# A fused sequence block on one core: edge terms one sample ahead, graph queries on ACT, reordered stages

## The edit

The reductions of the adjacency of the next sample are done near the end of DVE's list (`G:adj`, now for the sample that follows); only the first sample's are done in its own phase (`G:adj0`). The bias and scale of the queries move from DVE to ACT, in the form scale x q + (scale x bias). All lists are new; ACT's has one `T:exp` and one `T:gelu` (activation tables) in a steady phase instead of two of each. The lists of `BEGIN` and `END` are changed likewise and are left out here.

```diff
 ORDER = {
     "PE": '''
-        F:low1 A:v F:low2 L:n2 F:low3 F:low4 A:m0 A:m1 F:sum L:n2b A:m2 A:m3 F:self A:m4 A:x0
-        L:lq A:m5 A:m6 F:gq0 F:gk A:m7 L:lk A:x1 A:e0 A:e1 F:gq1 F:gkt A:e2 A:e3 A:p0 A:e4 F:s0 A:e5 A:p1 A:e6 L:lv
-        A:e7 A:p2 A:p3 L:lkt A:ot F:s1 L:lqt A:yt A:wo F:t0 L:lc A:n1 F:t1 L:ly A:n1b F:pv A:h0 A:h1 F:n0 A:h2 A:h3
-        F:n0b A:w2a0 F:q L:n3b F:k A:w2a1 A:w2b0 A:w2b1 L:lo
+        F:low1 L:n2 F:low2 A:v F:low3 F:low4 A:m0 A:m1 L:n2b F:sum A:m2 F:self A:m3 A:m4 L:lq A:x0 A:m5 F:gq0 A:m6
+        F:gk A:m7 F:gq1 A:x1 A:e0 A:e1 L:lk A:e2 F:gkt A:e3 A:p0 F:s0 A:e4 A:e5 A:p1 L:lv A:e6 A:e7 F:s1 A:p2 A:p3
+        L:lkt A:ot L:lqt F:t0 A:yt L:lc A:wo F:t1 A:n1 F:pv A:n1b L:ly F:n0 A:h0 A:h1 F:n0b A:h2 F:q L:n3b F:k A:h3
+        A:w2a0 A:w2a1 A:w2b0 A:w2b1 L:lo
     "DVE": '''
-        F:low1 A:v L:n2 F:low3 L:n2b F:low4 A:m0 A:m1 A:m2 F:sum A:m3 F:self A:m4 A:x0 L:lq A:m5 A:m6 A:m7 F:gq0 A:x1
-        F:gv L:lk F:gq1 F:gk G:adj F:s0 L:lv L:ls F:r0 A:ot F:s1 A:wo F:r1 L:lc A:n1 A:n1b L:ly L:n3b F:pv F:n0 F:n0b
-        F:q F:rq F:k S:cq S:rk S:ck L:tanh A:w2b L:lo
+        F:low1 L:n2 A:v F:low3 L:n2b F:low4 A:m0 A:m1 A:m2 F:sum A:m3 F:self A:m4 A:x0 A:m5 A:m6 A:m7 L:lq A:x1 F:gv
+        F:gk L:lk F:s0 L:lv F:r0 F:s1 A:ot F:r1 L:ls A:wo A:n1 L:lc A:n1b F:pv F:n0 F:n0b L:ly L:n3b F:q F:rq F:k S:cq
+        S:rk G:adj S:ck L:tanh A:w2b L:lo
     "ACT": '''
-        F:low2 T:exp L:n2 L:n2b F:gk A:e0 A:e1 L:lq A:e2 A:e3 L:lk A:e4 A:p1 A:e5 A:e6 A:e7 F:s0 A:p3 L:lkt A:yt L:lqt
-        F:s1 F:t0 A:n1 F:t1 A:n1b L:ly T:gelu A:h0 A:h1 T:exp F:n0 F:n0b T:gelu A:h2 A:h3 F:q L:n3b F:rq F:k L:tanh
-        S:rk
+        F:low2 T:exp L:n2 L:n2b F:gq0 F:gk A:e0 L:lq A:e1 F:gq1 A:e2 A:e3 L:lk A:e4 A:p1 A:e5 F:s0 A:e6 A:e7 A:p3
+        L:lkt F:s1 L:lqt A:yt F:t0 F:t1 A:n1 A:n1b F:n0 F:n0b L:ly T:gelu A:h0 A:h1 F:q A:h2 F:rq F:k L:n3b L:tanh
+        A:h3 S:rk
     "SP": '''
-        N:x A:neg0 A:neg1 S:stack L:store N:adj
+        A:neg0 N:adj N:x A:neg1 S:stack L:store
...
-        act_gat = progress("act_gat", "kt e0 e1 t0 t1")
+        act_gat = progress("act_gat", "q0 kt q1 e0 e1 t0 t1")
...
+            def gat_query(it, s, d, q):
+                if d == 0 and begun(it, s):
+                    act.wait_ge(*pre_dve.at("gbq"))
+                act.wait_ge(*pe_gat.at(s, it, f"q{d}"))
+                for m in range(C):
+                    k = d * C + m
+                    last = act.activation(q[:, m, :], FB[:, 1, m * T:(m + 1) * T], ACT.Identity,
+                                          bias=vec("gbq")[:, k:k + 1], scale=float(DH) ** -0.5)
+                last.then_inc(*act_gat.inc(f"q{d}"))
...
-            def gat_adj(it, s):
+            def edges(it, s):
...
+            def first_edges(it, s):
+                if begun(it, s):
+                    edges(it, s)
+
+            def next_edges(it, s):
+                if s == 0:
+                    edges(it, 1)
+                elif it < PAIRS - 1:
+                    edges(it + 1, 0)
...
-            def gat_query(it, s, d, q):
-                dve.wait_ge(*pe_gat.at(s, it, f"q{d}"))
-                for m in range(C):
-                    k = d * C + m
-                    last = dve.tensor_scalar(q[:, m, :], FB[:, 1, m * T:(m + 1) * T], vec("gbq")[:, k:k + 1],
-                                             float(DH) ** -0.5, ALU.add, ALU.mult)
-                last.then_inc(*dve_gat.inc(f"q{d}"))
```

More of the change, by code:

```diff
@@ L40 @@
     "PE": '''
[L41 to L45, removed]
+        F:low1 F:low2 K:b_low2 A:v F:low3 F:low4 F:sum F:self A:m0 A:m1 K:b_n2 A:m2 F:gq0 A:m3 A:m4 A:x0 A:m5 F:gk
+        A:m6 A:m7 F:gq1 F:gkt A:x1 A:e0 A:e1 F:s0 A:e2 A:e3 K:b_low3 A:p0 A:e4 A:e5 K:b_low4 A:p1 F:s1 A:e6 A:e7
+        K:b_n2b A:p2 A:p3 K:b_self A:ot M:mod F:t0 K:b_lq A:yt K:b_gq0 M:modT K:b_lk K:b_gv A:wo K:b_s0 K:b_lv F:t1
+        K:b_lkt A:n1 F:pv A:n1b K:b_s1 F:n0 K:b_lqt K:b_t0 A:h0 A:h1 F:n0b K:b_lc K:b_t1 A:h2 F:q F:k K:b_ly A:h3
+        A:w2a0 A:w2a1 A:w2b0 K:b_pv K:b_n3b A:w2b1 K:b_n0 K:b_lo K:b_n0b K:b_q
     '''.split(),
     "DVE": '''
-        F:low1 A:v F:low3 F:low4 G:adj F:sum F:self A:m0 A:m1 F:gq0 A:m2 A:m3 A:m4 A:x0 A:m5 A:m6 A:m7 F:gv F:gq1 A:x1
-        F:gk F:s0 F:r0 F:s1 A:ot F:r1 A:wo A:n1 A:n1b M:mod F:pv F:n0 F:n0b F:q F:rq F:k S:cq S:rk S:ck A:w2b
+        F:low1 A:v F:low3 F:low4 F:sum F:self A:m0 A:m1 A:m2 A:m3 G:adj0 A:m4 A:x0 A:m5 F:gv A:m6 A:m7 F:gk A:x1 F:s0
+        F:r0 F:s1 A:ot F:r1 A:wo A:n1 M:mod A:n1b F:pv F:n0 F:n0b G:adj F:q F:rq F:k S:cq S:rk S:ck A:w2b
     '''.split(),
     "ACT": '''
-        T:gelu F:low2 F:gk T:exp A:e0 A:e1 A:e2 A:e3 A:e4 A:p1 A:e5 M:mod F:s0 A:e6 A:e7 A:p3 F:s1 A:yt F:t0 F:t1 A:n1
-        A:n1b F:n0 F:n0b T:gelu A:h0 A:h1 F:q F:rq A:h2 F:k A:h3 S:rk
+        T:gelu F:low2 F:gq0 F:gk F:gq1 T:exp A:e0 A:e1 A:e2 A:e3 A:e4 F:s0 A:p1 A:e5 M:mod A:e6 A:e7 A:p3 F:s1 A:yt
+        F:t0 F:t1 A:n1 A:n1b F:n0 T:gelu A:h0 A:h1 F:n0b F:q F:rq A:h2 F:k A:h3 S:rk
     '''.split(),
     "POOL": '''
-        F:low F:parq A:para A:xb1 G:r0 G:r1 A:xb2 F:parf
+        A:para F:low F:parq A:xb1 G:r0 G:r1 A:xb2 F:parf
     '''.split(),
     "SP": '''
-        A:neg0 N:x N:adj A:neg1 S:stack
+        N:adj A:neg0 N:x A:neg1 S:stack
     '''.split(),
@@ L64 @@
     "PE": '''
-        F:low1 A:v F:low2 L:n2 F:low3 F:low4 A:m0 A:m1 F:sum L:n2b A:m2 A:m3 F:self A:m4 A:x0
-        L:lq A:m5 A:m6 F:gq0 F:gk A:m7 L:lk A:x1 A:e0 A:e1 F:gq1 F:gkt A:e2 A:e3 A:p0 A:e4 F:s0 A:e5 A:p1 A:e6 L:lv
-        A:e7 A:p2 A:p3 L:lkt A:ot F:s1 L:lqt A:yt A:wo F:t0 L:lc A:n1 F:t1 L:ly A:n1b F:pv A:h0 A:h1 F:n0 A:h2 A:h3
-        F:n0b A:w2a0 F:q L:n3b F:k A:w2a1 A:w2b0 A:w2b1 L:lo
+        F:low1 L:n2 F:low2 A:v F:low3 F:low4 A:m0 A:m1 L:n2b F:sum A:m2 F:self A:m3 A:m4 L:lq A:x0 A:m5 F:gq0 A:m6
+        F:gk A:m7 F:gq1 A:x1 A:e0 A:e1 L:lk A:e2 F:gkt A:e3 A:p0 F:s0 A:e4 A:e5 A:p1 L:lv A:e6 A:e7 F:s1 A:p2 A:p3
+        L:lkt A:ot L:lqt F:t0 A:yt L:lc A:wo F:t1 A:n1 F:pv A:n1b L:ly F:n0 A:h0 A:h1 F:n0b A:h2 F:q L:n3b F:k A:h3
+        A:w2a0 A:w2a1 A:w2b0 A:w2b1 L:lo
     '''.split(),
     "DVE": '''
-        F:low1 A:v L:n2 F:low3 L:n2b F:low4 A:m0 A:m1 A:m2 F:sum A:m3 F:self A:m4 A:x0 L:lq A:m5 A:m6 A:m7 F:gq0 A:x1
-        F:gv L:lk F:gq1 F:gk G:adj F:s0 L:lv L:ls F:r0 A:ot F:s1 A:wo F:r1 L:lc A:n1 A:n1b L:ly L:n3b F:pv F:n0 F:n0b
-        F:q F:rq F:k S:cq S:rk S:ck L:tanh A:w2b L:lo
+        F:low1 L:n2 A:v F:low3 L:n2b F:low4 A:m0 A:m1 A:m2 F:sum A:m3 F:self A:m4 A:x0 A:m5 A:m6 A:m7 L:lq A:x1 F:gv
+        F:gk L:lk F:s0 L:lv F:r0 F:s1 A:ot F:r1 L:ls A:wo A:n1 L:lc A:n1b F:pv F:n0 F:n0b L:ly L:n3b F:q F:rq F:k S:cq
+        S:rk G:adj S:ck L:tanh A:w2b L:lo
     '''.split(),
     "ACT": '''
-        F:low2 T:exp L:n2 L:n2b F:gk A:e0 A:e1 L:lq A:e2 A:e3 L:lk A:e4 A:p1 A:e5 A:e6 A:e7 F:s0 A:p3 L:lkt A:yt L:lqt
-        F:s1 F:t0 A:n1 F:t1 A:n1b L:ly T:gelu A:h0 A:h1 T:exp F:n0 F:n0b T:gelu A:h2 A:h3 F:q L:n3b F:rq F:k L:tanh
-        S:rk
+        F:low2 T:exp L:n2 L:n2b F:gq0 F:gk A:e0 L:lq A:e1 F:gq1 A:e2 A:e3 L:lk A:e4 A:p1 A:e5 F:s0 A:e6 A:e7 A:p3
+        L:lkt F:s1 L:lqt A:yt F:t0 F:t1 A:n1 A:n1b F:n0 F:n0b L:ly T:gelu A:h0 A:h1 F:q A:h2 F:rq F:k L:n3b L:tanh
+        A:h3 S:rk
     '''.split(),
     "POOL": '''
-        F:low F:parq L:parl A:para A:xb1 G:r0 L:xb3 A:xb2 G:r1 F:parf
+        F:low A:para A:xb1 L:parl F:parq F:parf G:r0 L:xb3 G:r1 A:xb2
     '''.split(),
     "SP": '''
-        N:x A:neg0 A:neg1 S:stack L:store N:adj
+        A:neg0 N:adj N:x A:neg1 S:stack L:store
     '''.split(),
@@ L89 @@
     "PE": '''
[L90 to L94, removed]
+        K:b_low2 K:b_n2 L:n2 K:b_low3 A:v A:m0 K:b_low4 K:b_n2b K:b_self L:n2b A:m1 K:b_lq A:m2 A:m3 A:m4 K:b_gq0 L:lq
+        A:x0 L:lk A:m5 A:m6 A:m7 K:b_lk L:lv A:x1 A:e0 A:e1 A:e2 L:lkt A:e3 K:b_gv K:b_s0 A:p0 L:lqt A:e4 K:b_lv A:e5
+        A:p1 L:lc A:e6 A:e7 K:b_lkt L:ly K:b_s1 A:p2 K:b_lqt K:b_t0 A:p3 K:b_lc K:b_t1 A:ot L:n3b K:b_ly A:yt K:b_pv
+        K:b_n3b A:wo A:n1 A:n1b K:b_n0 A:h0 A:h1 A:h2 A:h3 A:w2a0 A:w2a1 L:lo A:w2b0 A:w2b1 K:b_lo K:b_n0b K:b_q
     '''.split(),
     "DVE": '''
-        L:n2 L:n2b A:v A:m0 A:m1 A:m2 A:m3 A:m4 A:x0 A:m5 A:m6 A:m7 A:x1 L:lq L:lk A:ot L:lv L:ls A:wo A:n1 A:n1b L:lc
-        L:ly L:n3b L:tanh A:w2b L:lo
+        L:n2 L:n2b A:v A:m0 A:m1 A:m2 A:m3 A:m4 L:lq A:x0 L:lk A:m5 A:m6 A:m7 A:x1 L:lv L:ls L:lc L:ly L:n3b A:ot A:wo
+        A:n1 A:n1b L:tanh L:lo A:w2b
     '''.split(),
     "ACT": '''
-        T:exp L:n2 L:n2b A:e0 A:e1 A:e2 A:e3 L:lq A:e4 A:p1 A:e5 A:e6 A:e7 L:lk A:p3 A:yt L:lkt L:lqt A:n1 A:n1b
-        T:gelu A:h0 A:h1 T:exp L:ly T:gelu A:h2 A:h3 L:n3b L:tanh
+        T:exp L:n2 L:n2b L:lq L:lk A:e0 A:e1 A:e2 L:lkt A:e3 L:lqt A:e4 A:p1 A:e5 A:e6 A:e7 A:p3 L:ly A:yt A:n1 A:n1b
+        T:gelu A:h0 A:h1 A:h2 A:h3 L:n3b L:tanh
     '''.split(),
     "POOL": '''
-        L:parl A:para A:xb1 A:xb2 L:xb3
+        A:para A:xb1 A:xb2 L:parl L:xb3
     '''.split(),
@@ L374, in build @@
```

(18 more changed lines are left out.)

## What the kernel has to compute

```python
x = low_rank(x, cond)     # y = gelu((x@a1)@b1); (y@a2)@b2 + x; a, b made from cond
x = graph(x, cond, adj)   # graph attention to the first 20 tokens, edges as below
x = attention(x, cond)    # adaLN, softmax attention with 16 heads of 16, adaLN, MLP 256-1024-256
x = linear(x, cond)       # linear attention with adaLN

# graph attention, for both directions d of the edges
self_feat = concat([v, q_exp]) @ W_self.T + b_self
A = adj if d == 0 else swapaxes(adj, 1, 2)        # 256 x 256 x 11 per sample, int32
A = A[:, :, :20, :]
cond = A.sum(-1)
vb = A @ w_bias + b_bias
qh = self_feat @ Wq[d].T + bq[d]
kh = self_feat[:, :20] @ Wk[d].T + bk[d]
aff = einsum('bnhd,bmhd->bnhm', qh, kh) / sqrt(16)
w = softmax(where(cond > 0, aff, NEG) + vb)
```

## Baseline

| | |
|---|---|
| median of the runs | 1213.13 us (1210.59 to 1214.96) |
| profiled execution, its span | 1211.48 us, 1209.8 us |
| busy: PE, PEld, DVE, ACT, POOL | 1099.1, 850.0, 874.4, 550.8, 111.7 us |
| chain that ended last, by engine | DVE 43%, PE 42%, issue 5%, ACT 4%, DMA 3% |
| activation table loads on ACT, 540 to 812 us | 16, of 1283 ns each |
| granted PE clock | 0.99 mean, 1.00 in the steady phases |

### Its profile

One profiled execution on the slowest core, in us unless ns is written; L12 is line 12 of the kernel. 1 busy time (PEld: TensorE's weight loads), 2 busy tenths in 40 slices (PEclk: granted clock), 3 DMA queues, 4 the chain that ended last, 5 costly groups with the idle time before them and its releaser, 6 DMA issues.

```text
span 1209.8 us, 19652 instructions
## 1 busy us (share of the span) xinstructions
PE 1099.1 (91%) x7750; PEld 850.0 (70%) x7750; DVE 874.4 (72%) x1744; ACT 550.8 (46%) x930; POOL 111.7 (9%) x213
## 2 busy tenths in 40 slices
PE   5787999999999999999999999999999999999798
PEld 2565767777777867777786767777786777777476
DVE  2558496886959687795959688695968779595533
ACT  2133436264454625355454626445463536446343
POOL 1010101010100101010010101010010101001000
PEclk9899999999999999999999999999999999999899
DMA  9612120405022030403113050402204040301200
GB/s 378 251 45 59 39 50 1 111 2 111 2 60 53 10 103 1 112 1 82 31 41 72 1 111 2 111 2 62 51 12 101 1 111 2 92 12 43 46 9 9
DMA packets 49071, 72.46 MB, mean 60 GB/s; under 512 B 8258, under 2 KB 37586, under 8 KB 48082
## 3 DMA queue, kind: packets, MB, share of 16 engines
q1 hardware_dynamic: 48980, 71.21, 22.0%
HBM read 54.12 MB, written 16.79 MB: 59 GB/s over the span
## 4 chain that ended last, share of the span: by engine, by line
DVE 43%; PE 42%; issue 5%; ACT 4%; DMA 3%; POOL 2%; SPq 1%; DVEq 0%; ACTq 0%; POOLq 0%
PE SS L617 12%; PE VB L617 11%; DVE mx_ L1371 10%; PE FB L617 10%; PE LB L617 4%; DVE S L1291 2%; DVE S L1288 2%; DVE mx_f L1293 2%; DVE sm_f L1300 2%; DVE S L1295 2%; DMA W<-in_low 2%; POOL PR L603 2%; ACT L1110 1%; PE FB L785 1%; DVE bias L1227 1%
## 5 line engine op out<-in xcount | busy, mean ns | idle before, releaser
L617 PE MATMUL SS<-stack 98*128 98x256 bf16 (+1 forms) x1024 | 147.2, 277 | 19.4 <-DMA stack<-scr 7.4
L1371 DVE TENSOR_REDUCE mx_<-SS 128x4 f32<-128x1024 f32 x128 | 150.3, 1217 | 4.1 <-PE SS L617 4.1
L1066 ACT ACTIVATE probs<-SS 128x1024 f32<-128x1024 f32 x128 | 125.8, 1025 | 56.0 <-PE SS L617 56.0
L617 PEld LDWEIGHTS SS<-stack 98*128 98x128 bf16 (+1 forms) x1024 | 93.8, 99 | 67.1 <-DVE mx_ L1371 15.9
L617 PE MATMUL SS<-xm_a,W 128*128 128x256 f32 x512 | 117.3, 382 | 0.1
L617 PE MATMUL VB<-big_a,W 128*128 128x256 f32 x512 | 115.6, 379 | 0.0
L617 PEld LDWEIGHTS SS<-xm_a,W 128*128 128x128 f32 x512 | 94.8, 190 | 17.3 <-issue 5.4
L617 PEld LDWEIGHTS VB<-big_a,W 128*128 128x128 f32 x512 | 96.2, 190 | 12.4
L603 POOL TENSOR_TENSOR PR<-PR,ri_f 128x640 f32<-128x640 f32 x32 | 40.6, 1270 | 552.9 <-DVE ri_f L1302 552.9
L1343 DVE TENSOR_SCALAR big_f<-FB,V 128x256 f32<-128x256 f32 x64 | 27.9, 478 | 67.5 <-PE FB L617 67.5
L1003 ACT ACTIVATE kt<-FB 128x128 f32<-128x128 f32 x16 | 4.4, 277 | 147.9 <-PE FB L617 147.9
(11 more groups left out here) (223 smaller groups left out, 2153.0 us busy)
## 6 DMA issues: line engine op xcount, KB each, us to landing
stack<-scr SPq DMA_DIRECT2D x256, 64.0 KB, 3.2
scr<-part SPq DMA_DIRECT2D x96, 128.0 KB, 1.9
stack<-scr SPq DMA_DIRECT2D x64, 128.0 KB, 3.3
graph<-in_adj SPq DMA_DIRECT2D x16, 440.0 KB, 4.1
W<-in_low SPq DMA_DIRECT2D x2, 2048.0 KB, 19.5
x<-in_x SPq DMA_DIRECT2D x16, 256.0 KB, 4.2
W<-in_w SPq DMA_DIRECT2D x1, 4096.0 KB, 16.9
out_x<-lout SPq DMA_DIRECT2D x16, 256.0 KB, 3.5
```

The lines of the kernel that those rows point to most:

```text
L617: return pe.matmul(out_, lhsT, rhs, start=start, stop=stop)
L1066: act.activation(probs[:, u % 4, :, :].rearrange("p a t -> p (a t)"), SS[:, u % 2, :], ACT.Exp)\
L1371: dve.tensor_reduce(mx2[:, :, 2 * u:2 * u + 2].rearrange("p t k -> p k t"), SS[:, u % 2, :].rearrange("p (k t n) -> p k t n", k=2, t=TT), ...
```

## Forecast, written ahead of the run

DVE and PE were taken to bound a steady phase, the chain of waits running through DVE; 1.7 and 0.8 us gave 2.5 us x 14 phases, 35 us, plus some 5 for filling and draining: 1173 us, range 1150 to 1200.

## Timing with the edit

New time over old: 0.9654, so faster.

| | before | after |
|---|---|---|
| median of the runs | 1211.86 us (1210.13 to 1214.96) | 1170.35 us (1168.94 to 1171.74) |
| ratio | | 0.9654, 95% interval 0.9635 to 0.9674 |
| profiled execution, its span | 1211.48, 1209.8 us | 1168.94, 1167.2 us |

A forecast was written before the change was run, and what follows sets the result against it.

The forecast's parts named there:

- The step that DVE sheds 5.7 us in that stretch, so that PE takes over as the bound and 1.7 us a phase are gained: Attention's maxima to end of graph softmax: DVE's serial part loses about 5.7 us, PE becomes the bound, 1.7 us gained.
- The step that more work behind the keys' matmul removes most of the 1.42 us wait for the stack, 0.8 us a phase: After the keys' matmul: more PE work covers the DRAM trip, removing most of the 1.42 us `stack` wait; 0.8 us.
- The step that two table loads fewer are mostly off the path: On ACT, each phase: two table loads fewer give ACT 2.6 us, mostly off the path.
- the sum: Whole kernel: 2.5 us x 14 phases is 35 us, plus some 5 from filling and draining, making 1173 us.
- The step that the reductions just fit between the last two splits on DVE: Between DVE's last two splitting steps, where it waits for ACT: reductions should just fit, third split parts being gathered last.
- filling and draining: Start and end of the run: some 5 us more, as the second sample's reductions also leave the path there.

## Looking back

### Why the prediction was right in its time and wrong in part of its reason

**The main cause.** The change is worth 41.5 us (ratio 0.9654) because its two halves need each other. The moves alone, with the reductions put where DVE had idled, took 1213.78 us against 1211.96; the new lists alone took 1244.89 against 1211.08; together they take 1170.35. The lists fit PE's matmuls so closely that PE idles 0.3 instead of 1.9 us from the attention's first scores to its norm, and that stretch can be 34.3 us long only because DVE's work in it fell from 35.0 to 30.2 us. Put back under the new lists, the reductions cost 3.8 us a phase and the queries 1.15. So both engines bounded that stretch: DVE with the work that its list has ahead of the graph's softmax, PE with the order of its list. Taking away one bound showed only the other. The traces also show where each half acts. From the first scores to the second turn of the maxima the median phase took 14.87 us before, 13.07 in the changed kernel, 13.07 with the reductions put back and 13.88 with both moves undone, so there the new order gains mostly by itself. From that turn to the norm the changed kernel takes 21.28 us, and 25.05 with the reductions put back: there, ahead of the graph's softmax, the new order pays only with the moves.

**The step that DVE sheds 5.7 us in that stretch, so that PE takes over as the bound and 1.7 us a phase are gained.** The outcome came, with 2.4 us like for like, and PE is the bound now (80% of the chain). The reason is what failed. The chain ran through DVE there, and that was read as: what DVE sheds is time until PE is full. But PE's 1.9 us of idle time in the stretch were waits built into its own list, for the graph's input, for two maxima and for the attention's output. With DVE's load gone and the old lists kept, those waits stayed, the stretch stayed at 36.05 us, and DVE waited 2.6 us a phase for PE instead. The moves' own share is nought; they pay only under the new lists. The Trainium skill, Perfetto Trace Analysis, section Optimization Strategy, says to look for the gaps on the engine to be filled and what ends each; the traces agree so far that PE's gaps of the kernel before, 0.32, 0.26 and 0.27 us at the start of the attention, 0.69 for the attention's output and 1.43 us behind the softmax, are gone in the changed kernel. The first three stayed in every run that kept the old order there, whatever DVE shed; the last two went with the earlier softmax.

**The step that more work behind the keys' matmul removes most of the 1.42 us wait for the stack, 0.8 us a phase.** Wrong: the wait was read from one phase. From the low-rank part's first turn to the first scores PE takes 6.25 us in the median phase before and 6.24 after. The row of 1.42 us belonged to the one phase of 7.7.

**The step that two table loads fewer are mostly off the path.** The stretch behind the norm, where they lay, gained 0.65 us like for like, which the sum had left out. The wait of 1.43 us for POOL is gone there. With the moves and the earlier softmax alone, the table loads still there, it was gone too, and the phase was only 0.13 us shorter: 0.5 us were gained ahead of the norm and 0.4 lost behind it, where PE then waited for two norms. What the table loads have of the 0.65 us was not run alone and is not shown. The Trainium skill, ScalarE: Activation LUTs, section What ACT_TABLE_LOAD costs, gives about 1283 ns for the load itself; the trace agrees, 1283 ns each.

**The step that the reductions just fit between the last two splits on DVE.** True only with the new lists. DVE's wait for ACT there was 0.70 us in the kernel before, and the reductions take 3.75 us, so the last split and the tanh step behind it come later. Timeline of DVE in the changed kernel, at the end of a phase, and the row of PE that needs the last of them:

```profile
600.58 1.06 DVE L1234 TENSOR_REDUCE cond_<-graph 128x80 f32<-128x880 int32 x1
...
604.33 0.68 DVE L1375 TENSOR_TENSOR part<-big_f,part 128x512 bf16<-128x512 f32 x1
604.93 0.68 DVE L1472 SCALAR_TENSOR_TENSOR sil_l<-sil_l,xm_l 128x512 f32<-128x512 f32 x1
606.82 1.89 PE L616 MATMUL LB<-sil_l,W 128*128 128x256 f32 x8
```

The tanh step (`sil_l`) ends at 605.61 us and PE's last matmul, which needs it, starts at 606.82 behind other matmuls. With the old lists the same place made that matmul wait 2.14 us a phase, and the moves alone, put there, took 1249.99 us. The prediction looked at the split parts as what would come late, and not at the step behind them in the list.

**The sum.** 2.5 us a phase were predicted and 3.03 measured; filling and draining gave 2.1 us, not 5. That the total came so near, 1173 against 1170.35 us, is partly luck: the 0.8 us for the stack did not come, 1.7 turned out as 2.4, 0.65 behind the norm were not in the sum, and the 5 us were too many.

**What stays open.** The moves with the earlier graph softmax and the later query softmax reach 68.60 us a phase; the other 2.68 us come from the rest of the lists, 1.76 from the scores to the norm and 0.93 behind the norm. Of the 1.76, 1.52 us lie between the first scores and the second turn of the maxima (14.59 against 13.07 us), where the waits for the graph's input and the maxima stood. Which change of order there removes them was not run alone.

### What to carry to other kernels

With fixed lists on every engine, an engine on the chain of waits may be one of two bounds: before counting what it sheds, list the idle gaps of the other nearly full engine, and ask which of them the freed work really ends. Work moved and lists that use the room have to be tried together; here each alone was worth nothing or cost 3%, and a search that takes one step at a time would have dropped both. Read a wait in several phases before it goes into a sum.

### What had not been expected of the hardware

Nothing in the operations themselves: the query's scale and bias took 479 ns on DVE and 471 ns on ACT, and the reductions kept their 1.06 to 1.07 us in their new place. What surprised was how sharply the tight lists answer to lateness. 3.8 us of work put back on DVE cost 3.8 us a phase, although DVE was busy only 30.2 of 34.3 us there: an engine waits for the step that stands next in its list, and with the reductions back ACT's wait of up to 3.2 us for the graph's softmax became PE's wait of up to 2.6 us for the attention's probabilities.
